# Late layers of a transformer kernel: two parts of eight groups, routing work in other steps, slots cleared earlier, rows loaded ahead of weights

### What is the reference?

```
h = relu(_linear(x, ff_w1, ff_b1))                       # relu network
x = _layernorm(x + _linear(h, ff_w2, ff_b2), g3, b3)
...
scores = sigmoid(x @ router_w.T); s = scores + bias       # expert layer
group_score = top_k(s.reshape(-1, 4, 4), 2)[0].sum(-1)
gidx = top_k(group_score, 2)[1]                           # 2 of 4 groups
topk_idx = top_k(where(emask, s, -1.0), 4)[1]             # 4 of 16 experts
tw = 2.5 * scores[topk_idx] / sum                         # combine weights
h = einsum('td,edf->etf', x, gate_w); u = einsum('td,edf->etf', x, up_w)
y = einsum('etf,efd->etd', silu(h) * u, down_w)
routed = einsum('etd,te->td', y, combine)
sh = silu(x @ sh_gate_w) * (x @ sh_up_w) @ sh_down_w
return routed + sh
```

### What was edited?

- The two parts are groups 0 to 7 and 8 to 15, the batches 4 groups each. Each part has 19 tiles, 38 in all, as before.
- The relu stage makes the choices and slots of batches 0 and 1 alone, one or two parts of `route` in a step. Batches 2 and 3 and both tables are made in the shared stage.
- The slots are cleared by 30 transfers during the first of the two attention layers that stand before the relu stage in one phase; POOL makes the pattern ahead of that phase's first step.
- Sends begin at group 10 of the relu stage, 4 in each step, then 3 in each of the shared stage's; they go on into the second part there. Tile 0 has 6 sends, each later tile 3, until all 128 are out.
- SyncE loads the rows of tile + 2 before the weights and down weights of tile + 2, not behind them.
- Results of the first part are loaded back from tile 21 on (25 before); those of eight groups, not six, are left for after the last tile.

```diff
-CHUNKS = ((0, 10), (10, NG))
-BATCHES = ((0, 4), (4, 8), (8, 10), (10, NG))
+CHUNKS = ((0, 8), (8, NG))
+BATCHES = ((0, 4), (4, 8), (8, 12), (12, NG))
...
-ROUTE = {6: (0, (0, 1, 2, 3)), 7: (0, (4, 5)), 8: (0, (6, 7)), 10: (1, (0, 1, 2, 3)), 11: (1, (4, 5)), 12: (1, (6, 7)),
-         13: (2, (0, 1, 2, 3)), 14: (2, (4, 5, 6, 7))}
-COUNT_AT, PLACE_AT = {8: 0, 12: 1, 15: 2}, {8: 0, 12: 1, 15: 2}
-REST_AT, ROUTE_D_AT, COUNT_D_AT = 1, 5, 10
-SEND_AT, SENDS_R, SENDS0, SENDS1 = 9, 4, 3, 3
+ROUTE = {6: (0, (0, 1, 2)), 7: (0, (3, 4)), 8: (0, (5, 6)), 9: (0, (7,)),
+         10: (1, (0, 1)), 11: (1, (2, 3)), 12: (1, (4,)), 13: (1, (5,)), 14: (1, (6,)), 15: (1, (7,))}
+COUNT_AT, PLACE_AT = {8: 0, 12: 1}, {9: 0, 15: 1}
+REST_AT = 1
+ROUTE_S = {1: (2, (0, 1)), 2: (2, (2, 3)), 3: (2, (4,)), 4: (2, (5,)), 5: (2, (6, 7)),
+           8: (3, (0, 1)), 9: (3, (2, 3)), 10: (3, (4,)), 11: (3, (5,)), 12: (3, (6, 7))}
+COUNT_S, PLACE_S, TABLE_S = {4: 2, 11: 3}, {6: 2, 13: 3}, {7: 0, 14: 1}
+SEND_AT, SENDS_R, SENDS_S, SENDS_0, SENDS_1 = 10, 4, 3, 6, 3
...
 # attention phase, SyncE
+                if sent:
+                    sp.wait_ge(empty_set, 1)
+                    for g in range(1, NG):
+                        sp.wait_ge(prep_ready, nth(g, NP))
+                        for slots in sent:
...
+                            sp.dma_start(tiles[:, lo:hi], empty.rearrange("p t w -> p (t w)").unsqueeze(1).broadcast_to(
+                                (P, hi - lo, TILES * RW))).then_inc(cleared, 16)
...
 # late phase, SyncE
             load_raw(1)
-            sp.wait_ge(dump_set, 1)
-            clear_slots(0)
             for c in range(EG):
                 store_parts(c)
                 if c + 2 < EG:
                     load_raw(c + 2)
-            clear_slots(1)
...
             for tile in range(NTT):
+                if tile + XR < NTT:
+                    load_rows(tile + XR)
                 if 0 < tile and tile + WB - 1 < NTT:
                     load_weights(tile + WB - 1)
                 if 0 < tile and tile + DB - 1 < NTT:
                     load_down(tile + DB - 1)
-                if tile + XR < NTT:
-                    load_rows(tile + XR)
...
 # late phase, GpSimd
             for tile in range(NTT):
-                if tile >= 1:
+                if tile == 0:
+                    pool.wait_ge(x_split, NG + 1)
+                else:
                     give_back(tile - 1)
-                    if tile < FROM[1]:
-                        send(1, SENDS1 * (tile - 1), SENDS1)
+                if tile < FROM[1]:
+                    on_way = send_next(SENDS_1 if tile else SENDS_0, on_way)
...
 # late phase, DVE
                 relu_step(g)
                 if g in PLACE_AT:
                     find_slots(PLACE_AT[g])
-            make_table(0)
             low_rows(0)
             for g in range(NG):
...
-                if ROUTE_D_AT <= g < ROUTE_D_AT + 8:
-                    route(3, (g - ROUTE_D_AT,))
-                if g == ROUTE_D_AT + 8:
-                    find_slots(3)
-                if g == ROUTE_D_AT + 9:
-                    make_table(1)
+                if g in ROUTE_S:
+                    route(*ROUTE_S[g])
+                if g in PLACE_S:
+                    find_slots(PLACE_S[g])
+                if g in TABLE_S:
+                    make_table(TABLE_S[g])
```

More of the change, by code:

```diff
@@ L39 @@
                ("ff1", 4 * D), ("ff1b", 4), ("ff2", 4 * D), ("router", 16), ("rbias", 64),
-               ("ereset", 384), ("glowmask", 16), ("ident4", 2 * S), ("tri", P), ("multiples0", 40), ("multiples1", 24),
-               ("tileno", 32), ("four_ones", 4), ("treset2", 32), ("treset4", 64), ("treset6", 96), ("greset", 96),
+               ("ereset", 256), ("glowmask", 16), ("ident4", 2 * S), ("tri", P), ("multiples0", 32), ("multiples1", 32),
+               ("tileno", 32), ("four_ones", 4), ("treset4", 64), ("greset", 64),
                ("result", 64), ("spare", 4), ("first0", 4), ("first1", 4)]:
@@ L112, in in_layers, with attention_phase @@
         step(L.at + NG - 1, 1, False, L, L, layers[n + 1] if n + 1 < len(layers) else None)
-def attention_phase(nc, ps, C, x_res, y_res, x_in, ctx_in, key_mask, run, ahead=(), setup=None, begun=None):
+def attention_phase(nc, ps, C, x_res, y_res, x_in, ctx_in, key_mask, run, ahead=(), setup=None, begun=None,
+                    sent=(), empty=None):
     load_x = 0 in run
@@ L255, in attention_phase @@
             qscale_copied = sem("qscale_copied")
+        if sent:
+            zero_set = sem("zero_set")
+            empty_set = sem("empty_set")
+            cleared = sem("cleared")
         block = ctx.enter_context(nc.Block())
@@ L282, in _ @@
                     sp.dma_start(buffer, array).then_inc(loaded_ahead, 16)
+                if sent:
+                    sp.wait_ge(empty_set, 1)
+                    for g in range(1, NG):
+                        sp.wait_ge(prep_ready, nth(g, NP))
+                        for slots in sent:
+                            tiles = slots.rearrange("(n p t) w -> p n (t w)", p=P, t=TILES)
+                            n = tiles.shape[1]
+                            lo, hi = n * (g - 1) // (NG - 1), n * g // (NG - 1)
+                            sp.dma_start(tiles[:, lo:hi], empty.rearrange("p t w -> p (t w)").unsqueeze(1).broadcast_to(
+                                (P, hi - lo, TILES * RW))).then_inc(cleared, 16)
                 with sp.Fori(0, NG // 2 - 1) as i:
@@ L291, in _ @@
                         loads(i * 2 + (s + 2), s)
+            if sent:
+                sp.wait_ge(cleared, 16 * len(sent) * (NG - 1))
         @block.gpsimd
@@ L356, in prep @@
             def prep(g, s, L):
+                if sent:
+                    nc.gpsimd.memset(empty, 0.0).then_inc(zero_set, 1)
+                    pool.wait_ge(zero_set, 1)
+                    nc.gpsimd.tensor_copy(empty[:, :, D:RW].rearrange("p t (g e) -> p t g e", e=WG)[:, :, :, GE],
+                                          C["spare"].unsqueeze(2).broadcast_to((P, TILES, EG))).then_inc(empty_set, 1)
                 if L.a == 0:
@@ L1074, in late_phase @@
         sh_loaded = sem("sh_loaded")
-        zero_set = sem("zero_set")
-        dump_set = sem("dump_set")
-        zeroed = [sem(f"zeroed{c}_") for c in range(len(CHUNKS))]
         b_part = sem("b_part")
@@ L1169, in load_raw @@
                     sp.dma_start(raw[:, c % 2, i], array[:, experts, :]).then_inc(raw_loaded[c % 2], 16)
[L1171 to L1174, removed]
             def store_parts(c):
@@ L1202, in load_rows @@
                 c = chunk_of(tile)
+                table_of(tile)
                 if tile in FROM:
@@ L1238, in _ @@
                     load_raw(c + 2)
-            clear_slots(1)
             for i in (0, 1):
                 sp.wait_ge(parts_stored[i], 32)
-            for c in range(len(CHUNKS)):
-                sp.wait_ge(zeroed[c], 16)
             for tile in range(WB):
@@ L1319, in send @@
                 lo, hi = CHUNKS[c]
-                if first == 0:
-                    pool.wait_ge(zeroed[c], 16)
                 for i in range(first, min(first + n, 2 * (hi - lo) * TILES)):
@@ L1335, in give_back, with send_next @@
                                                  acc[:, tile % AB, t, :], None).then_inc(returned[tile % AB], 16)
[L1338 to L1341, removed]
+            def send_next(n, on_way):
+                first = 2 * (CHUNKS[0][1] - CHUNKS[0][0]) * TILES
+                send(0, on_way, n)
+                send(1, max(on_way - first, 0), max(on_way + n - max(on_way, first), 0))
+                return on_way + n
             biased_x(0)
@@ L1344, in _ @@
             for g in range(NG):
+                if g + 1 < NG:
+                    pool.wait_ge(summed, nth(g))
+                    biased_x(g + 1)
                 root(g)
-                if g + 1 < NG:
-                    biased_x(g + 1)
                 if g == 1:
@@ L1352, in _ @@
                 if g >= SEND_AT:
-                    send(0, on_way, SENDS_R)
-                    on_way += SENDS_R
+                    on_way = send_next(SENDS_R, on_way)
                 norm_power(g)
@@ L1358, in _ @@
                 pool.wait_ge(x_split, n + 1)
-                send(0, on_way, SENDS0)
-                on_way += SENDS0
-            send(0, on_way, 2 * (CHUNKS[0][1] - CHUNKS[0][0]) * TILES)
+                on_way = send_next(SENDS_S, on_way)
             for tile in range(NTT):
-                if tile >= 1:
+                if tile == 0:
+                    pool.wait_ge(x_split, NG + 1)
+                else:
                     give_back(tile - 1)
-                    if tile < FROM[1]:
-                        send(1, SENDS1 * (tile - 1), SENDS1)
+                if tile < FROM[1]:
+                    on_way = send_next(SENDS_1 if tile else SENDS_0, on_way)
             give_back(NTT - 1)
@@ L1467, in _ @@
                     high_weights(g - 1)
-            copy_counts(COUNT_AT[NG - 1])
```

(18 more changed lines are left out.)

### What does the profiler show before the change?

The page is one execution under the profiler, slowest core; times in us unless marked ns, Lnnn a source line. Parts: engine busy times, 40 slices in busy tenths (PEclk is TensorE's granted clock), DMA queues, the critical chain, the costliest instruction groups (busy, mean ns, idle before and its releaser), DMA issues. The chain is left out here.

```text
span 2000.5 us, 48705 instructions
## 1 busy us (share of the span) xinstructions
PE 1794.0 (90%) x18012; PEld 1367.1 (68%) x18012; DVE 1487.9 (74%) x4059; ACT 977.3 (49%) x2040; POOL 617.3 (31%) x754
## 2 busy tenths in 40 slices
PE   7999998788879999999999999789959798899994
PEld 4666666577765666666666666567748677778883
DVE  5777776677745888888888888679957566667885
ACT  5566662466654555555554555255543233334341
POOL 1111010111101322332223232254755355654342
PEclk9999996899997999999999999889979899999997
DMA  3100000000000000000100010275021255566884
GB/s 145 33 21 31 21 21 1 1 1 0 1 22 1 1 0 0 0 0 1 33 22 31 21 31 10 67 275 195 32 110 42 78 190 177 192 192 201 265 274 132
DMA packets 71330, 143.66 MB, mean 72 GB/s; under 512 B 8496, under 2 KB 35504, under 8 KB 65584
## 3 DMA queue, kind: packets, MB, share of 16 engines
q1 hardware_dynamic: 60208, 122.52, 18.7%
q0 software_dynamic: 11008, 19.68, 2.7%
HBM read 94.11 MB, written 48.05 MB: 71 GB/s over the span
## 5 line engine op out<-in xcount | busy, mean ns | idle before, releaser
L530 DVE TENSOR_REDUCE mx<-ps 128x8 f32<-128x512 f32 x384 | 262.1, 683 | 160.3 <-PE ps L750 160.2
L421 ACT ACTIVATE ex<-ps 128x512 f32<-128x512 f32 x384 | 230.3, 600 | 265.4 <-PE ps L771 263.4
L771 PE MATMUL ps<-pack,sh 128*128 128x128 f32 x1536 | 252.2, 287 | 29.9 <-DVE sh L532 29.0
L532 DVE TENSOR_TENSOR sh<-ps,mx 128x512 f32<-128x512 f32 x384 | 265.5, 691 | 13.2
L1445 ACT ACTIVATE late_hT<-ps 128x512 f32<-128x512 f32 x184 | 110.3, 600 | 307.6 <-PE ps L1563 282.8
L787 PEld LDWEIGHTS ps<-vblk,ex 128*64 128x64 f32 x6144 | 214.4, 140 | 66.0 <-issue 66.0
L787 PE MATMUL ps<-vblk,ex 128*64 128x32 f32 x6144 | 257.4, 227 | 0.0
L771 PEld LDWEIGHTS ps<-pack,sh 128*128 128x128 f32 x1536 | 170.2, 143 | 122.0 <-issue 65.2
L1334 POOL DMA_INDIRECT done<-late_acc,late_to_i x152 | 147.7, 972 | 200.8 <-DVE late_acc L2015 165.9
L750 PE MATMUL ps<-kblk,qd 32*64 32x256 f32 x3072 | 207.7, 387 | 1.5 <-issue 1.5
L2015 DVE SCALAR_TENSOR_TENSOR late_acc<-ps,late_w,late_acc 128x128 f32<-128x128 f32 x456 | 128.0, 343 | 46.6 <-PE ps L1610 39.5
(11 more groups left out here) (317 smaller groups left out, 3457.5 us busy)
## 6 DMA issues: line engine op xcount, KB each, us to landing
late_wbuf<-parts SPq DMA_DIRECT2D x38, 1024.0 KB
sent<-late_rows SPq DMA_DIRECT2D x1, 12136.0 KB, 37.7
late_rows<-sent SPq DMA_DIRECT2D x38, 296.0 KB
late_down<-in_down SPq DMA_DIRECT2D x38, 256.0 KB
ctxT<-in_ctx SPq DMA_DIRECT2D x32, 256.0 KB, 2.8
sent<-late_rows SPq DMA_DIRECT2D x1, 7400.0 KB, 25.1
late_raw<-done SPq DMA_DIRECT2D x11, 512.0 KB
x_res<-in_x SPq DMA_DIRECT2D x16, 256.0 KB, 2.9
```

Of the source, the lines that this page charges most:

```text
L421: nc.scalar.activation(ex[:, u % 2], UB[u % 4].rearrange("p (c n) -> p c n", n=P), ACT.Exp).then_inc(e_ready, 1)
L530: nc.vector.tensor_reduce(mx[:, u % 2], sc, AX.X, ALU.max).then_inc(max_done, 1)
L532: nc.vector.tensor_tensor(sh[:, u % 4].rearrange("p (h k) -> p h k", k=S), sc, mx[:, u % 2].unsqueeze(2).broadcast_to((P, HH, S)), ALU.sub ...
L771: last = nc.tensor.transpose(UB[u % 4][:, c * P:(c + 1) * P], sh[:, u % 4, c * P:(c + 1) * P], ident)
```

### What were the times without the change?

| what | before |
|---|---|
| median of 3 runs | 2000.6 us (1999.92 to 2000.62) |
| profiled execution, its time and its span | 2002.31 us, 2000.5 us |
| busy in the span: PE, DVE, ACT, POOL | 1794.0, 1487.9, 977.3, 617.3 us |
| granted clock of PE, mean | 0.957 |
| 1280 to 1330 us (relu stage begins): PE busy, clock, DMA share | 41.83 of 50 us, 0.86, 0.81 |
| 1440 to 1480 us (relu stage ends): PE busy | 11.80 and 5.86 of 20 us |
| 1500 to 1550 us (shared stage): PE and DVE busy | 48.76 and 39.72 of 50 us |
| 1700 to 1750 us (expert stage, with sends): PE and POOL busy | 44.63 and 30.16 of 50 us |
| 1800 to 1850 us (expert stage, no sends left): PE and POOL busy | 50.00 and 20.44 of 50 us |
| 1950 us to the end: PE busy | 23.06 of 51 us |

### What did the forecast say?

The prediction took PE to have most of the work in the late stages, so only its waits could pay. Gains of 27 us less costs of 20 us gave 7 us faster, 1993.5 us, expected range 1978 to 2004 us.

### What happened to the run time?

Change in run time: -0.38%.

The changed kernel takes 1993.11 us (median of 9 runs, 1987.99 to 2000.13) against 2000.54 us for the kernel before, timed with it. The ratio is 0.9962, with a 95% interval of 0.9947 to 0.9978: 7.4 us faster. The profiled execution has a span of 1991.2 us, 9.3 us less than the 2000.5 us of before.

What follows compares the result with a forecast made beforehand.

Steps and rivals of the forecast that it cites:

- End of the relu stage: PE's 18.5 us wait there for the first shared rows: batch 2's work and the first table leave the stage, 13 us off.
- Start of the relu stage: PE's 6.7 us wait there, from raw weights queued behind the clearing transfer, goes: 7 us gained with the slow clock behind it.
- The first tile's rows: The 6.3 us wait for them goes, as the first part's sends end about three groups before the shared stage: 7 us gained.
- VectorE's new work: In the shared stage, DVE, already busy for four fifths, takes on two batches of four groups and two tables: 4 us lost.
- The wait for the second part's rows: At tile 19, PE waits about 8 us for rows because the last two sends come in tile 17 behind four scatters.
- More tiles with sends: Waits of about 1.2 us fall in tiles that carry sends; 18 tiles carry them now, one of them six: 3 us lost.
- Tail: After the last tile, eight groups are left instead of six; two more loads cost 4 us.
- The pattern written by GpSimd: Making the pattern on POOL costs 1 us.

### Why was the prediction right, and where its steps were not?

The forecast was 1993.5 us, and the kernel took 1993.11 us, 7.4 us less than before. The main cause: the relu stage became 19 us shorter (185.9 to 166.7 us) and the shared stage 4 us, because choices, slots and a table left the point where PE waits for VectorE, raw weights no longer queued behind a long clearing transfer, and rows were ready at the first tile; 16 us were given back in the expert stage (380.7 to 396.4 us), where ScalarE and VectorE stand still while GpSimd issues long rows of indirect DMAs, and 4 us in the tail. With the sends of the expert stage left out the kernel took 1948.8 us. With two more of them in tile 0 it took 1982.9 us, ratio 0.9925.

These stages leave 3.7 us. The profiled spans differ by 9.3 us, and the other 5.6 us arose ahead of the second attention phase, where the work is the same in every kernel and where eight profiles differ by more than 9 us. So that the forecast met the time to within 1 us is in part luck.

- **End of the relu stage, forecast 13 us off the wait of 18.5 us.** Mechanism right, size too large: the wait fell by 9.0 us, to 9.5 us. The last layernorm, the last part of the choices and the placing of batch 1, twice as large as batch 2 was, still lie on it. PE's stage gained more than that wait, since PE was held less in front of it as well.
- **Start of the relu stage, forecast 7 us from the moved clearing.** Right for the clearing alone: moved alone it made the relu stage 6.3 us shorter, and the kernel took 1987.7 us, ratio 0.9973 (0.9957 to 0.9989). In the changed kernel that stage doesn't show it: with the clearing put back it was 166.8 us, with it moved 166.7 us. The new partition's first list is shorter, so the clearing transfer takes 31.1 us instead of 37.7, and ScalarE waits for raw weights for only 3.1 us instead of 9.2. So by the profiles the new partition alone removes that wait, and the term was counted apart from a change that already held it. (The times of the whole kernels don't agree; see below.) The two terms together, 20 us, came to 19.2 us; five profiles with the same relu stage spread from 162.7 to 169.5 us, so a closer match than that means nothing.
- **The first tile's rows, forecast 7 us, and VectorE's new work, forecast 4 us lost in the shared stage.** Together 3 us forecast, 4.1 us measured. The wait of 6.3 us for rows is gone. PE's waits for split rows in front of a product, in these stages and beyond the longest, grew only from 4.2 us (22.7 less 18.5, 4 times) to 6.1 us (15.6 less 9.5, 8 times). The loss was about half of the forecast.
- **The wait for the second part's rows, forecast 8 us.** The wait came where it was foreseen: PE waited 6.5 us, and the two intervals around tile 19 took 29.0 us instead of the 21.0 us of one tile with sends and one without. But with two more sends in tile 0, so that the last send came a tile earlier, the wait was gone and the two intervals still took 26.2 us, with ScalarE held there instead. So only 2.8 us of the 8 went with the rows, in one profile of each.
- **More tiles with sends, forecast 3 us.** This step failed. It took the price of a tile with sends as fixed, from 16 waits of 1.2 us, and asked nothing about their cause. One interval of the changed kernel took 20.4 us; with the 9.5 us behind it that is 6.9 us more than two usual tiles of 11.5 us. Of the nine intervals of 16 us or more in five kernels, eight (16.6 to 22.8 us) go with a pause of at most 1.54 us, or none, between GpSimd's DMAs of two tiles, where some 3 us are usual; the ninth is the 18.1 us in front of tile 19, where the rows were late. No such short pause stands without a long interval. The price bends with the length of the row: with one send beside the four scatters a tile takes 9.5 us, as with none; with two 10.0; with three 11.4 to 11.5; with four 11.4 or more, and once 20.3.
- **Tail, forecast 4 us.** Right: 47.9 us against 44.0.
- **The pattern written by GpSimd, forecast 1 us.** Not seen: PE's wait at the start of the second attention phase is 6.5 us in both profiles.

So in the stages that were forecast, the sum was 7 us and the profile has 3.7 us: the relu and the shared stage gave 23.3 us (forecast 23), the expert stage took 15.7 us (forecast 11), the tail 3.9 us (forecast 4) and the pattern nothing (forecast 1). The rest of what the profiles differ by is in none of the forecast's terms.

Two things stay open. With the clearing put back the kernel took 1999.1 us, ratio 1.0018 (1.0003 to 1.0033), 0.0056 above the ratio with it moved, though its relu stage is no longer. Its profile has 5.7 us more in the expert stage, in intervals of the kind just told, and 5.3 us more ahead of the relu stage, all of them before the second attention phase begins and so before either kernel clears anything. The difference also goes with PE's mean granted clock, 0.960 over its ten runs and 0.965 over the nine of the changed kernel: at the same value, 0.960, two runs with the clearing moved took 1999.2 and 2000.1 us and two with it put back 1998.8 and 1999.1 us. Whether the place of the clearing changes the clock, or chance did, wasn't isolated.

Nor is it known why ScalarE and VectorE are held. What ScalarE waits for is known: PE's products had ended 7.7 and 11.9 us before ScalarE went on, and without sends it follows within 0.2 us. What delays PE's signal during GpSimd's rows of DMAs the traces don't tell. The Trainium skill, "SBUF — State Buffer", section "SBUF: two separate sides", says that GpSimd and VectorE take turns at a shared pair of ports to SBUF, and that ScalarE never waits for another engine there. ScalarE was held longer than VectorE here (9.7 and 7.5 us), and VectorE's product takes 690 ns (median) in the changed kernel and 691 ns without sends, so no run here shows that lock at work, and by that rule alone ScalarE would not have waited. With the weights put back in front of a tile's rows the kernel took 1990.8 us, ratio 0.9985 (0.9967 to 1.0003), no difference outside the intervals.

### What carries over to other kernels?

When work is taken off one bottleneck and its cost is put on a stage that seems to have room, read what the room consists of: GpSimd's pause of 3 us in each tile looked idle, but each time it shrank to about 1.5 us or less ScalarE and VectorE stood still. Parts of a change that shorten the same wait must not be summed; here moving the clearing made that stage 6.3 us shorter alone and, by the profiles, not at all beside the new partition. When a forecast meets the time, add up the stages that it spoke of: here they held 3.7 us of the 9.3 us between the two profiles. And where a later part of the data starts earlier, follow its last producer to its first consumer: two late sends out of 128 made PE wait for 6.5 us.

### What did the runs show of the hardware?

- GpSimd issues an indirect DMA of 128 rows every 1.26 us (0.96 us each). Seven in a row cost a tile of 9.5 us about 1.9 us, five cost nothing, six about 0.5 us. Where a group of six to eight is followed by the next (four to eight) after 1.54 us or less, a tile takes 16.6 to 22.8 us, 7 to 13 us above those 9.5 us. In those stretches ACT and DVE stand still, though their own operations keep their lengths.
- In such a stretch ACT began 7.7 and 11.9 us after the end of the PE products that it waits for; without sends no more than 0.2 us after it.
- Busy DMA engines alone don't explain it: without the sends the share of busy DMA engines from 1700 to 1750 us was higher (0.64 against 0.55) and no wait showed.
- The stretch ahead of the relu stage took between 1278.8 and 1288.2 us in eight profiles, and in the two that were compared PE's granted clock differed for 50 us (0.68 and 0.89). From the second attention phase's first product to the relu stage, the same eight took 692.0 to 692.5 us.
